# A mixture-of-experts block with a state-space mixer on one core: the second expert bias as two fp32r passes over stacked rounded and low parts, with new slots for the steps around it

## Chip, cores and metric

One core of a Trainium2 chip runs the whole kernel. The metric is device time in microseconds. Names of engines: TensorE (PE in the profile; PEld is its weight load), VectorE (DVE), ScalarE (ACT), GpSimd (POOL) and SyncE (SP), which here issues nearly all transfers.

## What is computed

The input is x of 8 sequences of 512 tokens with 128 features, all f32. The block is: half a feed-forward step, a mixer, half a feed-forward step again (with the same weights).

```python
x = x + 0.5 * ffn(layernorm(x))
x = x + mixer(layernorm(x))
x = x + 0.5 * ffn(layernorm(x))

def ffn(x):                                   # 64 routed experts of width 32, top 8; 2 shared of width 256
    probs = softmax(x @ router_w + router_b)
    tw, ti = top_k(probs, 8);  tw = tw / sum(tw)
    for each expert e:
        cw_e = sum(where(ti == e, tw, 0))
        acc += cw_e * (silu(x @ W1_e + B1_e) @ W2_e + B2_e)
    return acc + sum over shared experts of (silu(x @ SW1 + SB1) @ SW2 + SB2)
```

The part of the second bias, sum over e of cw_e * B2_e, is one matrix product: B2 (64 experts by 128 features) against the weights cw (64 experts by 512 tokens of a sequence). The mixer is a selective state-space layer: a projection to z, x, B, C and dt, a causal convolution of 4 taps, softplus of dt, a scan over time with 4 heads, a gate silu(z), an RMS norm and an output projection.

## The kernel before

**Runs and slots.** A run is the feed-forward step of one half for one sequence; there are 16 in the order of RUNS (line 42). All experts are computed for all tokens: the hidden width is cut into 20 blocks of 128, four shared (SHARED) and sixteen routed (four experts each). A slot n is one block, so run r starts at slot 20r and there are 320 slots. In slot n TensorE issues `up(n)` (line 360): three fp32r matmuls of 512 columns that make one product of rounded and low parts (w_hi by xn_hi, w_hi by xn_lo, w_lo by xn_hi; L375 to L377) into one of three PSUM banks up_ps. It waits for the bank to be read, which is three blocks back. ScalarE applies silu to the block (L543), VectorE multiplies routed blocks by the expert's weight (`gated`, L704), and three slots later TensorE issues `down` (line 379), an f32 matmul of 512 columns into acc_ps (L389, two records each in the profile). After the down of block 4 (`k == SHARED`) comes the second bias at L393, one f32 matmul of b2q against the run's weights.

**Steps.** Every other step is put into a slot by hand. A run's router has the steps of RT and ROUTER (lines 55 to 67), as offsets from the run's first slot; there are five sets: "first" (run 0), "alone" (runs 1, 2 and 15) and 0, 1, 2 for r % 3 of the others. A mixer has the offsets of MT, Z_AT, CHAN_AT (lines 74 to 80) from anchor 31 + 30b. The five engine programs walk the slots in order and issue what falls into each: the up or gating or silu of the block first, then mixers by sequence, then routers by run, and on TensorE the downs last. An engine issues in this order and waits on semaphores, so a step that waits holds all behind it. Three runs and two mixers take 60 slots, after which the pattern repeats.

**The router's chain.** For one run: stats and moments (VectorE), rstd (GpSimd, `scale_and_shift`, four small operations), xn (r_xn, ScalarE, L549), xnT (four transposes on TensorE into bank b, L357, and a copy to r_xT), xn_hi and xn_lo, logits (TensorE L408, VectorE), peak, shifted (GpSimd), exp (ScalarE), top and rest (VectorE), top_probs and cwq (GpSimd L942, L948), cwT (four transposes into bank b, copied by ScalarE to `weights` at L575), rows_out (SP, four transfers of 16 rows to gate_rows in DRAM), and one broadcast load of gates for each routed block (L317). The exps of routers with r >= 3 are put into two places where a mixer has loaded ScalarE's exp table anyway: `softplus_exps` and `decays`.

**cwq.** It holds the normalized weights with tokens on partitions, laid out as 4 groups of 32 columns, of which 16 are used; the rest is zeroed once (L1010). Its transpose has expert 4j+q on partition 32q+j, so each group of 16 rows goes out in a transfer of its own, and b2q has zero rows to match.

**The mixer steps the prediction speaks of.** seg_rhs (GpSimd, two operations of 1 us per tile, L960 and L962) makes the right-hand sides for seg (TensorE L466, L468, banks c, d, a, c); the banks are freed by the convolution's taps on VectorE (L801). pre makes tok and then dx_after, dx and skip on GpSimd (L974 to L978); main (L502 to L511) consumes them. rstd of a mixer's norm runs the same four GpSimd operations as a router's.

Of the kernel before, what the change touches and what calls it, by code (L numbers as in the profile page):

```python
# [11 lines left out]
P = 128  # L12
# [38 lines left out]
LAG = 3  # L51
W1_CHUNK = 4


RT = dict(rows_out=0, ffn_y=23, ffn_yT=24, store=33)
ROUTER = {
    "first": dict(stats=-20, moments=-18, rstd=-19, xn=-15, xnT=-12, xn_hi=-11, logits=-8, peak=-7, shifted=-9,
             exp=-7, top=-3, rest=-2, top_probs=-4, cwq=-3, cwT=3, rows_out=1),
    "alone": dict(stats=-19, moments=-17, rstd=-17, xn=-17, xnT=-14, xn_hi=-13, logits=-11, peak=-11, shifted=-8,
             exp=-10, top=-7, rest=-6, top_probs=-7, cwq=-5, cwT=-2),  # L60
    0: dict(stats=-19, moments=-17, rstd=-14, xn=-16, xnT=-14, xn_hi=-6, logits=-13, peak=-13, shifted=-12, exp=-11,
       top=-11, rest=-7, top_probs=-6, cwq=-3, cwT=-1),
    1: dict(stats=-16, moments=-16, rstd=-15, xn=-14, xnT=-12, xn_hi=-11, logits=-11, peak=-11, shifted=-11, exp=-9,
       top=-9, rest=-8, top_probs=-5, cwq=-4, cwT=-4),
    2: dict(stats=-29, moments=-29, rstd=-28, xn=-28, xnT=-25, xn_hi=-11, logits=-23, peak=-23, shifted=-22,
       exp=-21, top=-9, rest=-9, top_probs=-8, cwq=-7, cwT=-5),
# [7 lines left out]
Z_AT, Z_BANK = [3, 4, 9, 6], "daac"  # L74
Z_ORDER = [0, 1, 3, 2]
CHAN_AT, CHAN_BANK = [6, 10, 12, 13], "dcda"
SEG_BANK = "cdac"
MT = dict(stats=-6, moments=-6, rstd=-6, xn=-5, xnT=-1, xT_lo=-1, neg_abs=9, exp=10, softplus=10, time=10, sums=18,
     taps=[1, 2, 2], conv_silu=4, seg_rhs=[12, 12, 16, 17], seg=[15, 18, 18, 19], decays=18, pre=21, mix=21,
# [3 lines left out]
WT = dict(hi=[-15, -13, -13, -9, -9], lo=[-14, -12, -12, -8, -8], mixer=9, mixer_lo=10)  # L83
# [130 lines left out]
def tensors(nc, ctx):  # L214
# [23 lines left out]
    m.b2q = m.small[:, C_B2:C_WOUT]  # L238

    m.xn_hi, m.xn_lo = sb("xn_hi", [P, 2, SEQ], F32R), sb("xn_lo", [P, 2, SEQ], F32R)  # L240
    m.weights = sb("weights", [P, 2, SEQ])
# [13 lines left out]
    m.cwq = sb("cwq", [P, 2, TPB, 4, 32])  # L255
# [37 lines left out]
    "consts", "cwq_zeroed", "w1_hi", "w1_lo_dve", "w1_lo_pool", "win_hi", "win_lo", "a_exp", "a_neg", "half_sb2",  # L293
# [3 lines left out]
    "r_stats", "r_moments", "r_var", "r_neg_mean", "r_rstd", "r_shift", "r_xn", "r_xT", "xn_hi", "xn_lo", "weights",  # L297
# [47 lines left out]
def tensor_program(pe, nc, m, s):  # L345
# [33 lines left out]
    def down(n):  # L379
# [153 lines left out]
def scalar_program(act, nc, m, s, a):  # L533
# [19 lines left out]
    def router(r, rel):  # L553
# [19 lines left out]
        if rel == STEPS[r]["cwT"]:  # L573
# [3 lines left out]
            act.sem_inc(s["b_read"], 1)  # L577
        if rel == STEPS[r]["ffn_y"]:
# [84 lines left out]

    def win_hi():
# [10 lines left out]
    for n in range(-LEAD, SLOTS + TAIL):  # L675
# [417 lines left out]
```

## Time and profile before

| | |
|---|---|
| time, median of 3 runs (us) | 737.17 (737.14 to 737.51) |
| profiled execution (us) | 737.33 |
| its span, first to last instruction (us) | 735.6 |
| busy: TensorE / weight load | 711.7 (97%) / 478.3 |
| busy: VectorE / ScalarE / GpSimd | 444.0 (60%) / 456.1 (62%) / 267.6 (36%) |
| granted TensorE clock, mean | 0.994 |
| chain that ended last, by engine | PE 79%, POOL 9%, DVE 5%, ACT 4% |
| second bias, L393 | 32 records of 592 ns |
| transfers of gate_rows / of gates, us to landing | 1.7 / 3.5 |

The time is that of the device; the span leaves out some 1.7 us before the first and after the last instruction. Matmuls are pipelined and their ends are modelled, so the time that one takes is read from the start of one to the start of the next, or from the chain of waits, which does this. An engine's idle time costs only if the chain that ends last passes through it.

### The profile page before, as it was taken

The numbers are of one execution on the slowest core, as the hardware profiler recorded it, in microseconds if no ns is written. First come the engines' busy times: TensorE is split into PE (matmuls) and PEld (weight loads), VectorE is DVE, ScalarE is ACT, GpSimd is POOL, SyncE is SP. The second block draws the span as 40 slices with busy tenths as digits, with TensorE's granted clock in tenths as the row PEclk, the third lists the DMA queues.
The fourth block names the chain that finished last, engine by engine and source line by source line (L and its number), as shares of the span: only waits on it lengthen the run. The fifth ranks groups of instructions, "written<-read, shape, count | busy, mean of one in ns | idle before, by whom it ended". The sixth has DMA issues, their size and how long they took to land.

```text
span 735.6 us, 9947 instructions
## 1 busy us (share of the span) xinstructions
PE 711.7 (97%) x3024; PEld 478.3 (65%) x3024; DVE 444.0 (60%) x1177; ACT 456.1 (62%) x833; POOL 267.6 (36%) x460
## 2 busy tenths in 40 slices
PE   6999999998999999989999999899999999999997
PEld 5566656775676667656766676567666756676664
DVE  3354576568476766674865766567667575673433
ACT  5556676667656765776577556855775578345642
POOL 4212153426251553263423542544335344331100
PEclk9999999999999999999999999999999999999999
DMA  7433323222233222331422233323122323333343
GB/s 294 136 116 132 107 93 127 69 95 94 78 104 101 79 94 79 115 111 54 130 79 87 87 104 97 115 72 108 64 95 78 109 95 106 105 115 100 128 160 97
DMA packets 41413, 77.37 MB, mean 105 GB/s; under 512 B 5520, under 2 KB 5648, under 8 KB 40976
## 3 DMA queue, kind: packets, MB, share of 16 engines
q1 hardware_dynamic: 41072, 76.44, 31.6%
q8 instruction: 25, 0.41, 0.2%
q10 hardware_dynamic: 288, 0.29, 0.2%
q14 instruction: 28, 0.23, 0.1%
HBM read 72.51 MB, written 4.19 MB: 104 GB/s over the span
## 4 chain that ended last, share of the span: by engine, by line
PE 79%; POOL 9%; DVE 5%; ACT 4%; issue 1%; DMA 1%; SPq 0%; POOLq 0%; DVEq 0%; ACTq 0%
PE acc_ps L389 31%; PE up_ps L376 8%; PE up_ps L375 8%; PE up_ps L377 8%; PE d_ps L511 4%; PE b_ps L357 3%; POOL seg_hi L960 2%; POOL seg_lo L962 2%; PE acc_ps L393 2%; PE b_ps L408 2%; PE a_ps L502 2%; PE a_ps L493 2%; PE d_ps L507 1%; ACT L595 1%; PE c_ps L477 1%
## 5 line engine op out<-in xcount | busy, mean ns | idle before, releaser
L389 PE MATMUL acc_ps<-hidden,w 128*128 128x512 f32 x640 | 326.1, 596 | 0.0
L704 DVE TENSOR_TENSOR hidden<-up_ps,gates 128x512 f32<-128x512 f32 x256 | 173.9, 686 | 195.8 <-ACT up_ps L543 176.7
L543 ACT ACTIVATE up_ps<-up_ps,small 128x512 f32<-128x512 f32 x256 | 166.7, 658 | 180.9 <-PE up_ps L377 180.3
L375 PE MATMUL up_ps<-xn_hi,w_hi 128*128 128x512 f32 x320 | 245.0, 766 | 2.8 <-ACT hidden L543 2.1
L376 PE MATMUL up_ps<-xn_lo,w_hi 128*128 128x512 f32 x320 | 126.5, 395 | 0.0
L389 PEld LDWEIGHTS acc_ps<-hidden,w 128*128 128x128 f32 x640 | 110.8, 191 | 24.0 <-issue 9.2
L377 PE MATMUL up_ps<-xn_hi,w_lo 128*128 128x512 f32 x320 | 126.2, 394 | 0.0
L375 PEld LDWEIGHTS up_ps<-xn_hi,w_hi 128*128 128x128 f32 x320 | 60.5, 189 | 79.1 <-issue 58.0
L376 PEld LDWEIGHTS up_ps<-xn_lo,w_hi 128*128 128x128 f32 x320 | 60.7, 190 | 70.5 <-issue 70.0
L377 PEld LDWEIGHTS up_ps<-xn_hi,w_lo 128*128 128x128 f32 x320 | 60.2, 188 | 14.4
L543 ACT ACTIVATE hidden<-up_ps,small 128x512 f32<-128x512 f32 x64 | 43.1, 687 | 26.5 <-PE up_ps L377 25.8
L960 POOL TENSOR_TENSOR seg_hi<-dA_hi,upto 128x512 fp32r<-128x512 f32 x32 | 33.4, 1042 | 25.2 <-DVE dA_lo L791 25.2
L933 POOL TENSOR_TENSOR xn_lo<-r_xT,xn_hi 128x512 fp32r<-128x512 f32 x16 | 20.5, 1282 | 57.5 <-ACT xn_hi L564 57.4
L974 POOL TENSOR_TENSOR dx_after<-tok,dt_after 128x256 f32<-128x256 f32 x24 | 15.1, 628 | 70.8 <-ACT tok L648 70.6
L989 POOL TENSOR_SCALAR mean_sq<-sum_sq 128x1 f32<-128x1 f32 x32 | 7.2, 224 | 81.2 <-ACT square L655 80.8
L835 DVE TENSOR_TENSOR cb_mask<-tok,upto 128x128 f32<-128x128 f32 x32 | 16.2, 506 | 33.1 <-ACT tok L648 33.1
L801 DVE SCALAR_TENSOR_TENSOR gate_chan<-d_ps,small,gate_chan 128x511 f32<-128x511 f32 (+2 forms) x48 | 35.6, 742 | 0.6
L549 ACT ACTIVATE r_xn<-x_res,r_shift,r_rstd 128x128 f32<-128x128 f32 x64 | 26.3, 482 | 14.2 <-POOL r_shift L924 14.2
L511 PEld LDWEIGHTS d_ps<-dx,mix 128*128 128x128 f32 x256 | 33.3, 191 | 2.7 <-issue 1.3
L962 POOL TENSOR_TENSOR seg_lo<-dA_lo,upto 128x512 fp32r<-128x512 f32 x32 | 33.4, 1042 | 0.0
L511 PE MATMUL d_ps<-dx,mix 128*128 128x64 f32 x256 | 32.3, 269 | 0.0
L838 DVE TENSOR_TENSOR mix<-seg,cb_mask 128x512 f32<-128x512 f32 x32 | 29.5, 922 | 1.1
(184 smaller groups left out, 1087.5 us busy)
## 6 DMA issues: line engine op xcount, KB each, us to landing
gates<-gate_rows SPq DMA_DIRECT2D x256, 256.0 KB, 3.5
gate_rows<-weights SPq DMA_DIRECT2D x64, 32.0 KB, 1.7
out_x<-x_res SPq DMA_DIRECT2D x8, 256.0 KB, 3.6
x_res<-in_x SPq DMA_DIRECT2D x1, 1536.0 KB, 14.0
w<-in_w SPq DMA_DIRECT2D x1, 1280.0 KB, 10.4
gate_chan<-in_w SPq DMA_DIRECT2D x1, 1024.0 KB, 7.8
x_res<-in_x SPq DMA_DIRECT2D x2, 256.0 KB, 7.2
seg<-in_win SPq DMA_DIRECT2D x1, 386.0 KB, 10.8
```

The costliest lines, as they stand in the source:

```text
L375: nc.tensor.matmul(o, wh, m.xn_hi[:, r % 2, :], start=True, stop=False)
L376: nc.tensor.matmul(o, wh, m.xn_lo[:, r % 2, :], start=False, stop=False)
L377: nc.tensor.matmul(o, wl, m.xn_hi[:, r % 2, :], start=False, stop=True).then_inc(s["up_ready"], 1)
L389: nc.tensor.matmul(m.acc_ps[:, :], m.w2[:, k * P:(k + 1) * P], m.hidden[:, n % RING, :], start=k == 0, stop=k == BLOCKS - 1).then_inc(s["d ...
L511: last = nc.tensor.matmul(d_ps[:, h * HD:(h + 1) * HD], m.mix[:, t % 2, h, :], m.dx[:, t % 2, h * HD:(h + 1) * HD], start=True, stop=True)
L543: nc.scalar.activation(o if is_routed(n) else m.hidden[:, n % RING, :], o, ACT.Silu, bias=m.small[:, C_B1 + block_of(n):C_B1 + block_of(n) ...
L549: last = nc.scalar.activation(o[:, t, :], m.x[:, b, t * D:(t + 1) * D], ACT.Identity, bias=shift[:, t:t + 1], scale=rstd[:, t:t + 1])
L704: nc.vector.tensor_tensor(m.hidden[:, n % RING, :], m.up_ps[n % UP_BANKS][:, :], m.gates[:, g % GATE_RING, :], ALU.mult).then_inc(s["gated ...
L801: nc.vector.scalar_tensor_tensor(m.chan[:, c, back:], m.bank[bank][:, 0:SEQ - back], m.conv_w[:, c, TAPS - 1 - back:TAPS - back], m.chan[: ...
L838: nc.vector.tensor_tensor(m.mix[:, t % 2, :, :], m.seg[:, t, :, :], m.cb_mask[:, t % 2, :].unsqueeze(1).to_broadcast([P, NH, P]), ALU.mult ...
L960: nc.gpsimd.tensor_tensor(m.seg_hi[:, t, :, :], m.dA_hi[:, t, :].bitcast(F32).unsqueeze(2).to_broadcast([P, NH, P]), upto, ALU.mult)
L962: nc.gpsimd.tensor_tensor(m.seg_lo[:, t, :, :], m.dA_lo[:, t, :].bitcast(F32).unsqueeze(2).to_broadcast([P, NH, P]), upto, ALU.mult).then_ ...
```

## The change

The bias is split like the other fp32r operands. The kernel keeps B2 twice, one copy above the other (128 rows: 64 experts, and the same 64 again), rounds it to b2_hi once (ScalarE, in slot 0) and takes b2_lo = b2 - b2_hi (VectorE, slot 1). cwq holds the 64 weights twice as well, so its transpose gives the weights on partitions 0 to 63 and again on 64 to 127. ScalarE rounds all 128 rows to weights_r one slot after cwT, and VectorE replaces rows 64 to 127 by what the rounding left, one slot later. Two fp32r matmuls, b2_hi and b2_lo against weights_r, then give (hi + lo) times (hi + lo). They stand after the down of block 8 instead of block 4. The rows for the gates are now 64 neighbouring partitions and go out in one transfer. The zeroing of cwq goes. The slots of most router steps, and some of the mixer's, are new.

```diff
+B2_AT = SHARED + 4
-RT = dict(rows_out=0, ffn_y=23, ffn_yT=24, store=33)
+RT = dict(rows_out=0, ffn_y=23, ffn_yT=24, store=35)
 ROUTER = {
-    "first": dict(stats=-20, moments=-18, rstd=-19, xn=-15, xnT=-12, xn_hi=-11, logits=-8, peak=-7, shifted=-9,
-             exp=-7, top=-3, rest=-2, top_probs=-4, cwq=-3, cwT=3, rows_out=1),
-    "alone": dict(stats=-19, moments=-17, rstd=-17, xn=-17, xnT=-14, xn_hi=-13, logits=-11, peak=-11, shifted=-8,
-             exp=-10, top=-7, rest=-6, top_probs=-7, cwq=-5, cwT=-2),
-    0: dict(stats=-19, moments=-17, rstd=-14, xn=-16, xnT=-14, xn_hi=-6, logits=-13, peak=-13, shifted=-12, exp=-11,
-       top=-11, rest=-7, top_probs=-6, cwq=-3, cwT=-1),
-    1: dict(stats=-16, moments=-16, rstd=-15, xn=-14, xnT=-12, xn_hi=-11, logits=-11, peak=-11, shifted=-11, exp=-9,
-       top=-9, rest=-8, top_probs=-5, cwq=-4, cwT=-4),
-    2: dict(stats=-29, moments=-29, rstd=-28, xn=-28, xnT=-25, xn_hi=-11, logits=-23, peak=-23, shifted=-22,
-       exp=-21, top=-9, rest=-9, top_probs=-8, cwq=-7, cwT=-5),
+    "first": dict(stats=-19, moments=-15, rstd=-16, xn=-15, xnT=-13, xn_hi=-11, logits=-7, peak=-2, shifted=-8,
+             exp=-2, top=-2, rest=-2, top_probs=-7, cwq=3, cwT=3, rows_out=3),
+    "alone": dict(stats=-18, moments=-17, rstd=-16, xn=-16, xnT=-14, xn_hi=-10, logits=-13, peak=-10, shifted=-14,
+             exp=-8, top=-8, rest=-5, top_probs=-7, cwq=-4, cwT=-1),
+    0: dict(stats=-19, moments=-18, rstd=-19, xn=-16, xnT=-14, xn_hi=-5, logits=-13, peak=-13, shifted=-11, exp=-11,
+       top=-11, rest=-11, top_probs=-6, cwq=-3, cwT=-1),
+    1: dict(stats=-26, moments=-20, rstd=-21, xn=-18, xnT=-13, xn_hi=-12, logits=-10, peak=-10, shifted=-9, exp=-9,
+       top=-8, rest=-8, top_probs=-5, cwq=-5, cwT=-4),
+    2: dict(stats=-29, moments=-29, rstd=-27, xn=-27, xnT=-26, xn_hi=-16, logits=-23, peak=-23, shifted=-21,
+       exp=-21, top=-13, rest=-10, top_probs=-8, cwq=-7, cwT=-5),
 }
-Z_AT, Z_BANK = [3, 4, 9, 6], "daac"
+Z_AT, Z_BANK = [3, 4, 7, 6], "daac"
-CHAN_AT, CHAN_BANK = [6, 10, 12, 13], "dcda"
+CHAN_AT, CHAN_BANK = [7, 10, 12, 13], "dcda"
-MT = dict(stats=-6, moments=-6, rstd=-6, xn=-5, xnT=-1, xT_lo=-1, neg_abs=9, exp=10, softplus=10, time=10, sums=18,
-     taps=[1, 2, 2], conv_silu=4, seg_rhs=[12, 12, 16, 17], seg=[15, 18, 18, 19], decays=18, pre=21, mix=21,
+MT = dict(stats=-6, moments=-6, rstd=-6, xn=-4, xnT=-1, xT_lo=-2, neg_abs=7, exp=10, softplus=10, time=10, sums=18,
+     taps=[1, 2, 2], conv_silu=4, seg_rhs=[13, 17, 18, 18], seg=[17, 18, 18, 19], decays=18, pre=20, mix=21,
      main=23, y=23, state_dec=22, yT=27, rms=27, out=28)
-WT = dict(hi=[-15, -13, -13, -9, -9], lo=[-14, -12, -12, -8, -8], mixer=9, mixer_lo=10)
+WT = dict(hi=[-15, -13, -13, -9, -9], lo=[-14, -12, -12, -8, -8], b2=0, b2_lo=1, mixer=9, mixer_lo=10)
+for step in STEPS:
+    step.update(weights_hi=step["cwT"] + 1, weights_lo=step["cwT"] + 2)
...
-    m.cwq = sb("cwq", [P, 2, TPB, 4, 32])
+    m.cwq = sb("cwq", [P, 2, TPB, 2, E])
...
 def rows_out(r):
         sp.wait_ge(*done(s["weights"], r))
-        for q in range(EPB):
-            sp.dma_start(m.gate_rows[r % 2, q, :, :], m.weights[q * HE:q * HE + ROUTED, r % 2, :]
-                         ).then_inc(s["rows_out"], 16)
+        sp.dma_start(m.gate_rows[r % 2, :, :, :].rearrange("q j n -> (q j) n"), m.weights[0:E, r % 2, :]
+                     ).then_inc(s["rows_out"], 16)
...
-        if k == SHARED:
-            pe.wait_ge(*done(s["weights"], r))
-            nc.tensor.matmul(m.acc_ps[:, :], m.b2q, m.weights[:, r % 2, :], start=False, stop=False)
+        if k == B2_AT:
+            if r == 0:
+                pe.wait_ge(*done(s["b2_lo"], 0))
+            pe.wait_ge(*done(s["weights_lo"], r))
+            nc.tensor.matmul(m.acc_ps[:, :], m.b2_hi[:, :], m.weights_r[:, r % 2, :], start=False, stop=False)
+            nc.tensor.matmul(m.acc_ps[:, :], m.b2_lo[:, :], m.weights_r[:, r % 2, :], start=False, stop=False)
...
+        if rel == STEPS[r]["weights_hi"]:
+            nc.scalar.activation(m.weights_r[:, r % 2, :], m.weights[:, r % 2, :], ACT.Copy
+                                 ).then_inc(s["weights_hi"], 1)
...
+    def b2_hi():
+        act.wait_ge(s["small_in"], 16)
+        nc.scalar.activation(m.b2_hi[:, :], m.b2, ACT.Copy).then_inc(s["b2_hi"], 1)
...
+        if rel == STEPS[r]["weights_lo"]:
+            dve.wait_ge(*done(s["weights_hi"], r))
+            nc.vector.tensor_tensor(m.weights_r[E:, p, :], m.weights[E:, p, :], m.weights_r[E:, p, :].bitcast(F32),
+                                    ALU.subtract).then_inc(s["weights_lo"], 1)
...
+        if n == WT["b2_lo"]:
+            dve.wait_ge(*done(s["b2_hi"], 0))
+            nc.vector.tensor_tensor(m.b2_lo[:, :], m.b2, m.b2_hi[:, :].bitcast(F32), ALU.subtract
+                                    ).then_inc(s["b2_lo"], 1)
...
             for t in range(TPB):
                 last = nc.gpsimd.tensor_tensor(
-                    m.cwq[:, p, t, :, 0:E // 4], m.probs[:, p, t, :].rearrange("p (j q) -> p q j", q=4),
-                    m.top_inv[:, p, t:t + 1].unsqueeze(2).to_broadcast([P, 4, E // 4]), ALU.mult)
+                    m.cwq[:, p, t, :, :].rearrange("p u (q j) -> p u q j", q=EPB),
+                    m.probs[:, p, t, :].rearrange("p (j q) -> p q j", q=EPB).unsqueeze(1
+                                                                          ).to_broadcast([P, 2, EPB, ROUTED]),
+                    m.top_inv[:, p, t:t + 1].unsqueeze(2).unsqueeze(3).to_broadcast([P, 2, EPB, ROUTED]), ALU.mult)
...
-    nc.gpsimd.memset(m.cwq[:, :, :, :, :], 0.0).then_inc(s["cwq_zeroed"], 1)
-    pool.wait_ge(s["cwq_zeroed"], 1)
```

## Rows read from the trace of the kernel before

**Rows 1.** The page: busy us (share) of each engine; granted clock by slice, tenths.

```profile
PE 711.7 (97%) x3024; PEld 478.3 (65%) x3024; DVE 444.0 (60%) x1177; ACT 456.1 (62%) x833; POOL 267.6 (36%) x460
...
PEclk9999999999999999999999999999999999999999
```

**Rows 2.** Chain of waits near 31 us: start us, us, what it passed through.

```profile
30.84 0.86 PE acc_ps L393 x2
31.69 0.23 PE up_ps L375
```

**Rows 3.** Who waited for whom: total us, times, longest us.

```profile
PE b_ps L357 <- ACT r_xn L549: 8.1, 9, 3.6
...
PE b_ps L357 <- POOL cwq L948: 4.1, 5, 0.9
...
PE c_ps L466 <- DVE gate_chan L801: 1.9, 4, 0.5
...
PE a_ps L502 <- POOL dx_after L974: 1.2, 4, 0.5
```

**Rows 4.** Timeline of TensorE, slots 75 and 76: start, us, instruction, [idle before, releaser].

```profile
171.72 0.39 PE L377 MATMUL up_ps<-xn_hi,w_lo 128*128 128x512 f32 x1
172.74 0.63 PE L357 MATMUL b_ps<-ident,r_xn 128*128 128x128 f32 x4 [0.63 <-ACT r_xn L549]
...
175.45 0.50 PE L466 MATMUL c_ps<-seg_hi,after_r 128*128 128x512 f32 x1 [0.47 <-DVE gate_chan L801]
...
177.03 0.63 PE L357 MATMUL b_ps<-ident,cwq 128*128 128x128 f32 x4 [0.85 <-POOL cwq L948]
```

**Rows 5.** Chain of waits, 167 to 177 us.

```profile
167.27 0.52 DVE top L738 x4
167.79 0.78 DVE r_stats L718 x4
...
168.59 0.39 DVE r_moments L723 x4
...
174.90 0.69 POOL probs L942
...
175.73 1.17 POOL cwq L948 x4
```

**Rows 6.** Timeline of ScalarE near 171 us.

```profile
170.95 1.65 ACT L549 ACTIVATE r_xn<-x_res,r_shift,r_rstd 128x128 f32<-128x128 f32 x4 [1.80 <-POOL r_shift L924]
```

**Rows 7.** Timeline of GpSimd near 98 us and near 127 us.

```profile
98.09 1.04 POOL L962 TENSOR_TENSOR seg_lo<-dA_lo,upto 128x512 fp32r<-128x512 f32 x1
...
99.69 1.04 POOL L921 TENSOR_TENSOR r_rstd<-r_var,minus_half 128x4 f32<-128x4 f32 x1
...
126.88 1.11 POOL L921 TENSOR_TENSOR rstd<-var_eps,minus_half 128x4 f32<-128x4 f32 x1
...
128.28 0.61 POOL L974 TENSOR_TENSOR dx_after<-tok,dt_after 128x256 f32<-128x256 f32 x1
```

**Rows 8.** Timeline of VectorE near 96 us: the taps ahead of moments.

```profile
96.08 2.31 DVE L801 SCALAR_TENSOR_TENSOR gate_chan<-c_ps,small,gate_chan 128x511 f32<-128x511 f32 x3 [0.27 <-ACT gate_chan L637]
```

**Rows 9.** Groups of instructions: count | busy us, mean ns | idle before.

```profile
L976 POOL TENSOR_TENSOR dx<-tok,dt 128x256 f32<-128x256 f32 x32 | 23.6, 739 | 12.9 <-ACT tok L648 12.9
...
L948 POOL TENSOR_TENSOR cwq<-probs,top_inv 128x64 f32<-128x64 f32 x64 | 19.3, 335 | 1.7
...
L564 ACT ACTIVATE xn_hi<-r_xT 128x512 fp32r<-128x512 f32 x16 | 9.9, 621 | 0.1
```

**Rows 10.** Line L880 alone: ns min/median/max, first and last start us.

```profile
L880 DVE TENSOR_TENSOR w_lo<-gate_chan,w_hi x3: 693/693/1351, 7.6 to 13.0; 128x512 fp32r<-128x512 f32 x3
```

**Rows 11.** Chain of waits at the start, from the first run's weights to the first gates.

```profile
21.41 0.34 SPq L309
...
22.72 1.68 DMA gate_rows<-weights
...
24.41 3.76 DMA gates<-gate_rows
```

More of the change, by code:

```diff
@@ L237, in tensors @@
     m.router_w = m.small[:, C_RW:C_B2]
-    m.b2q = m.small[:, C_B2:C_WOUT]
+    m.b2 = m.small[:, C_B2:C_WOUT]
+    m.b2_hi, m.b2_lo = sb("b2_hi", [P, D], F32R), sb("b2_lo", [P, D], F32R)
     m.xn_hi, m.xn_lo = sb("xn_hi", [P, 2, SEQ], F32R), sb("xn_lo", [P, 2, SEQ], F32R)
-    m.weights = sb("weights", [P, 2, SEQ])
+    m.weights, m.weights_r = sb("weights", [P, 2, SEQ]), sb("weights_r", [P, 2, SEQ], F32R)
     m.gates = sb("gates", [P, GATE_RING, SEQ])
@@ L292 @@
     "rows_in", "small_in", "w1_shared_in", "w1_routed_in", "w2_in", "win_in", "x0_in", "x1_in", "x_in",
-    "consts", "cwq_zeroed", "w1_hi", "w1_lo_dve", "w1_lo_pool", "win_hi", "win_lo", "a_exp", "a_neg", "half_sb2",
+    "consts", "b2_hi", "b2_lo", "w1_hi", "w1_lo_dve", "w1_lo_pool", "win_hi", "win_lo", "a_exp", "a_neg", "half_sb2",
     "up_ready", "silu_done", "gated", "down_done", "ffn_y", "x_updated", "stored",
@@ L296 @@
     *[f"{bank}_{end}" for bank in "abcd" for end in ("ready", "read")],
-    "r_stats", "r_moments", "r_var", "r_neg_mean", "r_rstd", "r_shift", "r_xn", "r_xT", "xn_hi", "xn_lo", "weights",
+    "r_stats", "r_moments", "r_var", "r_neg_mean", "r_rstd", "r_shift", "r_xn", "r_xT", "xn_hi", "xn_lo", "weights", "weights_hi", "weights_lo",
     "logits", "peak", "shifted", "probs", "top", "rest", "top_sum", "top_inv", "top_probs", "cwq",
@@ L314, in gate_in @@
         if j == 0:
-            sp.wait_ge(s["rows_out"], (r + 1) * EPB * 16)
+            sp.wait_ge(s["rows_out"], (r + 1) * 16)
         sp.wait_ge(*done(s["gated"], g - GATE_RING))
@@ L413, in router @@
             pe.wait_ge(*done(s["cwq"], r))
-            transposed(b_ps, [m.cwq[:, r % 2, t, :, :].rearrange("p q j -> p (q j)") for t in range(TPB)],
+            transposed(b_ps, [m.cwq[:, r % 2, t, :, :].rearrange("p u e -> p (u e)") for t in range(TPB)],
                        s["b_ready"])
@@ L683, in scalar_program @@
                 w1_hi(c)
+        if n == WT["b2"]:
+            b2_hi()
         if n == WT["mixer"]:
@@ L1063, in packed @@
     win = np.concatenate([win[0:ZW], win[ZW + CB * P:], win[ZW:ZW + CB * P]], axis=0).T
-    b2q = np.zeros((4, 32, D), np.float32)
-    b2q[:, 0:E // 4] = f["b2"].reshape(E // 4, 4, D).transpose(1, 0, 2)
+    b2 = f["b2"].reshape(ROUTED, EPB, D).transpose(1, 0, 2).reshape(E, D)
     small = np.concatenate([
@@ L1068, in packed @@
         f["conv_w"].reshape(CB, P, TAPS).transpose(1, 0, 2).reshape(P, CB * TAPS),
-        f["router_w"], b2q.reshape(P, D), f["W_out"].reshape(D, 2, P).transpose(2, 1, 0).reshape(P, 2 * D)], axis=1)
+        f["router_w"], np.concatenate([b2, b2], axis=0), f["W_out"].reshape(D, 2, P).transpose(2, 1, 0).reshape(P, 2 * D)], axis=1)
     rows = np.concatenate([f["router_b"], f["dt_bias"], f["A_log"], f["D_param"]]).reshape(1, N_ROWS)
```

## The prediction

> **What bounds the kernel now.** I read the page first. TensorE is busy 97% of the span, VectorE 60%, ScalarE 62%, and TensorE's granted clock is nine tenths or more in every slice [rows 1], so nothing is to be had from the clock. A saving comes in two ways: less work on TensorE, or less of its idle time. Second, the chain of waits, because it prices one pass: the second bias, an f32 matmul of 512 columns at L393, holds TensorE for 0.86 us, an fp32r pass of 512 columns for 0.23 [rows 2]. Third, who waited for whom, for TensorE alone. Four waits matter: for r_xn, for cwq, for the taps that free bank c, and for dx_after [rows 3]. The first row holds a wait of 3.6 us at the start, the second one of some 0.8; what is left is 8.1 - 3.6 + 4.1 - 0.8 + 1.9 + 1.2 = 10.9 us in 20 waits. The view counts from the modelled end of the pass before, which is later than its cadence: at 172.74 it gives 0.63, but the pass before began at 171.72 and costs 0.23, so TensorE was free from 171.95 and lost 0.79 [rows 4]. With 0.15 more each, the 20 waits are 13.9 us, the most that a new layout can give in the steady part. Fourth, the timelines around these waits. The pattern repeats every 60 slots (three runs, two mixers), four times in all; I work out the first occurrence and multiply.
>
> **The second bias.** In 16 runs, one f32 matmul less and two fp32r passes more: 0.86 - 2 x 0.23 = 0.40 us each, 6.3 us in all. Nothing hides it: L393 stands between two other matmuls of a TensorE that is nearly always busy. Bounds: 0 if this fp32r form cost as much as f32, else 6.4; the up matmuls at L375 have the same form and size, so I take their price. From block 4 to block 8 it goes four slots later; its operands are then some seven slots old, so the added wait for weights_lo holds nothing back.
>
> **What its parts cost elsewhere.** Per run ScalarE gets one more copy of 128x512 (0.62 us, as L564 [rows 9]) and VectorE a subtraction of 64x512. The nearest row is L880 with 128x512: 0.69 us, once 1.35 [rows 10]; I take 0.69 and keep 1.35. Both engines are idle over a third of the span, and the reader comes seven slots later. Queued behind them are the block's silu and gating; TensorE feels these only when they fall three blocks behind, as there are three up banks. So I cost both at nothing; the cover is about a slot (0.70 + 0.86 = 1.56 us), and the price without it is rival 3. The 1.35 came while GpSimd ran. The Trainium skill (SBUF — State Buffer, "SBUF: two separate sides") says that a VectorE operation with two SBUF inputs and a GpSimd operation that reads SBUF shut each other out for a whole instruction. The row of L880 agrees with it; by that rule the subtraction takes the longer value wherever it meets GpSimd, which leaves the sum as it is and makes rival 3 the likelier. GpSimd's cwq doubles from 64 to 128 elements a piece: between 0.34 (64) and 0.74 (256, L976) lies 0.47 [rows 9], so four take 1.9 instead of 1.17 [rows 5]; +0.7 us, bounds 0 and +1.4. In the steady part this is ahead of its reader, as follows.
>
> **Slots 71 to 78 (163 to 181 us).** TensorE loses 0.79 before the transposes of run 5's r_xn (slot 75), 0.47 + 0.15 before the first seg, and 0.85 + 0.15 before run 4's cwT (slot 76) [rows 4]: 2.4 us. Behind it [rows 5] stands a chain that begins with ScalarE's block of slot 71 and the table load for softplus: VectorE's time steps, run 4's top, run 5's statistics and moments, rstd on GpSimd, then r_xn on ScalarE, which is idle 1.80 us ahead of it [rows 6]. On GpSimd two tiles of seg_rhs lie ahead of probs and cwq. The change puts top a slot later, behind the statistics; r_xn a slot later, so that ScalarE does the next block first; cwq a slot earlier with one tile of seg_rhs ahead of it; the first seg two slots later. New times, from the same end of slot 71's up: statistics at 167.27 instead of 167.79; moments end at 168.5; from there to r_xn it took 170.95 - 168.98 = 2.0, so r_xn runs from 170.5 to 172.1, and TensorE's transposes begin 0.14 later, at 172.3. But they also move a slot forward, to slot 74. TensorE reaches them at 171.95 - 1.56 + 0.47 (the second bias of run 3, now in slot 71) = 170.9, and loses 1.4. This is the part of the change that works against it. After that nothing is late: cwq ends at 170.4 + 2.0 (one tile [rows 7]) + 0.7 (probs) + 0.1 + 1.9 = 175.1; TensorE comes to cwT after 172.3 + 0.5 (transposes) + 0.86 + 1.56 + 0.70 = 175.9. A cwq at its upper bound ends at 175.8, just in time. Bank c is free long before slot 78. Gain 2.4 - 1.4 = 1.0, four times: 4.0 us. Bounds: 0, if r_xn comes at its old time one slot early, and 4 x 2.4 = 9.8.
>
> **Slots 42 to 47 (95 to 103 us).** Run 3's rstd stands on GpSimd behind two tiles of seg_rhs that end at 99.1 [rows 7], because VectorE's moments come after three taps [rows 8]. In the change moments follow one tap (96.08 + 0.77 + 0.4 = 97.2) and rstd precedes seg_rhs, so shift is there at 99.2 instead of 99.69 + 1.04 + 0.3 = 101.0. The wait before run 3's transposes, the other half of the first row of rows 3 (8.1 - 3.6 - 4 x 0.63 = 2.0, by starts 2.6), goes; what is late next is ScalarE's own order, a tap of chan ahead of r_xn, and that is 1 us ahead of TensorE. 2.6 us. The tiles of seg_rhs begin later for it, but their matmuls move two slots back.
>
> **Slots 55 to 58 (125 to 129 us).** dx_after of tile 1 waits on GpSimd behind the next mixer's rstd [rows 7]. With pre a slot forward both fall in slot 55, where the earlier mixer goes first, so TensorE's wait for dx_after goes: 1.2 by the view, 1.8 by starts [rows 3]. That rstd comes some 1 us later, its xn a slot later too, so ScalarE waits no longer for it than now.
>
> **The start.** The path to the first gated block goes through cwq (+0.7 here), then SP: the first issue ends at 21.75, the last transfer of four begins at 22.72 and takes 1.68; then the gates, 3.76 [rows 11]. One issue of 128 KB saves 1.0; its transfer lies between 1.68 (32 KB) and 3.76 (256 KB), by size 2.6. So -1.0 + 0.9 + 0.7 = +0.6 us, bounds -1.0 and +2.5. Of run 0's moved steps (peak, exp, top, cwq later, top_probs earlier) none passes another on its queue. b2_hi and b2_lo lie where ScalarE and VectorE wait for this path. The memset of cwq hid behind the first load.
>
> **The rest.** In runs 1, 2 and 15 cwT goes a slot later (1.56 us); one row transfer for four wins some 0.1, so the first gates come up to 1.5 us later, with three up banks ahead of TensorE. store goes two slots later on SP, behind two gate loads more; nothing waits for it but the end, and the last one has no gate load behind or ahead. The swaps of z and chan move TensorE's work between neighbouring slots.
>
> **Sum.** 6.3 + 4.0 + 2.6 + 1.8 - 0.6 = 14.1 us. The profiled execution took 737.33 (span 735.6 and 1.7 around it), 0.02% over the median of 737.17. Forecast 737.3 - 14.1 = 723.2 us.
>
> **Rivals.** (1) Only the passes count: the freed waits come back at the next late thing, as in slot 74. For it: the chains through the engines are as long as before, with one operation more on each of three engines. Against it: in slots 42 to 58 no chain ties the late step to TensorE's position. 737.3 - 6.3 + 0.6 = 731.6. (2) The fp32r form gives nothing, the layout does: 737.3 - 8.4 + 0.6 = 729.5. The rows of L375 speak against it. (3) Slower: the added copy and subtraction land where VectorE is behind already (slots 77 and 78 of every third run, and after the table loads of softplus and decay), and up waits for gating. If each of 16 runs paid 0.62 + 0.69 = 1.3 us, that is 21 against 14.1, so 744; it decides from 0.9 us a run. With 1.35 for the subtraction and two runs in three it is also 21. Against it: the share of idle time of both engines. (4) All idle time goes: 6.3 + 13.9 + 1.0 = 21.2, so 716.
>
> **How the numbers follow.** Forecast with its bounds (719.5 to 727.5): 0.60. Rival 1 (727.5 to 732.5): 0.22. Rival 2: 0.03. Rival 3: 0.07. Rival 4: 0.08. The range from 719 to 731.8 leaves out rivals 3 and 4 and the upper end of rival 1. A measurement here tells 0.2%, 1.5 us, from no change: faster 0.92, same 0.02, slower 0.06.
>
> **What would show it.** TensorE's busy time down by some 6 us and the passes of the second bias 0.23 apart; the waits for cwq gone but for the start; those for dx_after and bank c gone; a wait for r_xn of about 1.4 us by starts at four places, before the transposes in slot 74, and none in slot 46. It is wrong if TensorE waits for gating or silu where it has no such wait today, or if r_xn costs over 2.4 in slot 74.

## The result, and the profile after

The changed kernel takes 720.65 us (median of 4; 720.25 to 721.7), the kernel before 737.34 in the runs beside it: a ratio of 0.978, 95% interval 0.976 to 0.979. That is 16.7 us less, where the forecast was 14.1 less (723.2 us, range 719.0 to 731.8). The profiled execution took 720.33 us with a span of 718.6; before, 735.6. The spans differ by 17.0.

The page's busy time of the engines and granted clock by slice, which answer to [rows 1]:

```profile
PE 699.0 (97%) x3024; PEld 480.4 (67%) x3024; DVE 443.4 (62%) x1194; ACT 465.5 (65%) x850; POOL 268.6 (37%) x459
...
PEclk8999999999999999999999999999999999999999
```

TensorE is busy 12.7 us less, at the same share. Who waited for whom, TensorE alone, against [rows 3] (total us, times, longest us):

```profile
PE b_ps L360 <- ACT r_xn L555: 9.1, 5, 3.6
PE b_ps L360 <- POOL cwq L971: 1.5, 2, 1.2
PE b_ps L360 <- ACT ffn_y L591: 1.4, 2, 0.9
PE up_ps L378 <- ACT hidden L549: 1.4, 1, 1.4
PE up_ps L378 <- DVE hidden L719: 1.2, 1, 1.2
```

The waits for bank c and for dx_after have gone. Of those for cwq, the one at the start and a small one are left; of the nine for r_xn, the start and four. The waits for silu and gating stand once each, at the start. The four for r_xn stand before the transposes of slot 74, as this timeline of TensorE shows against [rows 4]:

```profile
166.32 0.40 PE L444 MATMUL a_ps<-xT_hi,wc_lo 128*128 128x512 f32 x1
168.07 0.63 PE L360 MATMUL b_ps<-ident,r_xn 128*128 128x128 f32 x4 [1.35 <-ACT r_xn L555]
...
171.65 0.60 PE L360 MATMUL b_ps<-ident,cwq 128*128 128x128 f32 x4
```

The pass at 166.32 costs 0.23, so TensorE was free from 166.55 and lost 1.5 us. In front of it stands ScalarE, in the chain of waits that answers to [rows 5]: from two table loads on it is never idle, and r_xn follows directly on a step of the mixer (before, ScalarE had been idle for 1.80 us there [rows 6]).

```profile
163.14 0.78 ACT gate_chan L646
163.92 0.55 ACT up_ps L549
164.47 0.55 ACT gate_chan L651
165.02 0.55 ACT up_ps L549
165.57 0.70 ACT gate_chan L646
166.27 0.01 issue
166.27 1.66 ACT r_xn L555 x4
```

The path that the prediction followed, through GpSimd, was no earlier: r_shift for the same r_xn ended at 166.24.

The second bias in the chain near 37 us: two passes of 0.23 where L393 took 0.86 [rows 2].

```profile
36.40 0.86 PE acc_ps L392 x2
37.26 0.23 PE acc_ps L398
37.49 0.23 PE acc_ps L399
```

**Where the time came from.** I read the start of the first up pass (L375 before, L378 after) of single slots off both timelines; the difference of the two starts is what the changed kernel has gained up to that slot. Its growth over a stretch of slots, added up over the periods of 60 slots, is what the stretch gave. The other columns are three of the kernels below, put in here because they belong side by side; all in us.

| slots (of each period) | forecast | changed | layout alone | passes alone | passes, narrow cwq |
|---|---|---|---|---|---|
| 0 to 20 | -0.6 + 0.4 | 1.0 | -0.5 | 0.3 | 1.6 |
| 25 to 45, 5 times | 5 x 0.40 = 2.0 | 1.1 | 0.1 | 0.0 | 0.0 |
| 45 to 55, 5 times | 2.6 + 2.0 | 5.5 | 3.2 | 2.0 | 1.9 |
| 55 to 65, 5 times | 1.8 | 1.6 | 2.1 | 0.2 | 0.0 |
| 65 to 80, 4 times | 4.0 + 1.6 | 6.5 | 3.2 | 1.2 | 3.3 |
| 80 to 85, 4 times | 0 | 0.8 | 0.8 | 0.0 | 0.0 |
| from 305 | 0.4 | 0.4 | 0.0 | 0.4 | 0.4 |
| sum | 14.2 | 17.0 | 8.8 | 4.0 | 7.3 |

Most places that repeat agree to some 0.1 us from one period to the next; slots 25 to 45 and 55 to 65 are exceptions. The start doesn't repeat: up pass 7 began between 28.3 and 29.6 us in eight profiles of kernels whose first steps are those of the changed kernel. The profile above has the earliest of them (28.31; the kernel before 29.00), so a part of its 1.0 us in slots 0 to 20 is luck, and differences between kernels are read from the slots behind 20.

### The profile page after: what moved, and what is told of

It is laid out like the page before. It is cut to its first block, busy times and chain, and to the rows that moved or that the text cites. A ratio compares the mean times of both kernels' runs of the same rounds, so it can differ in the third digit from the quotient of the medians.

```text
span 718.6 us, 9932 instructions
## 1 busy us (share of the span) xinstructions
PE 699.0 (97%) x3024; PEld 480.4 (67%) x3024; DVE 443.4 (62%) x1194; ACT 465.5 (65%) x850; POOL 268.6 (37%) x459
## 4 chain that ended last, share of the span: by engine, by line
PE 87%; ACT 6%; POOL 2%; DVE 2%; DMA 1%; issue 1%; DVEq 0%; POOLq 0%; ACTq 0%
PE acc_ps L392 35%; PE up_ps L379 9%; PE up_ps L378 9%; PE up_ps L380 9%; PE d_ps L517 4%; PE b_ps L360 3%; PE b_ps L414 2%; PE a_ps L499 2%; PE a_ps L508 1%; PE d_ps L513 1%; PE c_ps L483 1%; ACT r_xn L555 1%; ACT up_ps L549 1%; PE c_ps L360 1%; PE c_ps L484 1%
## 5 line engine op out<-in xcount | busy, mean ns | idle before, releaser
L549 ACT ACTIVATE up_ps<-up_ps,small 128x512 f32<-128x512 f32 x256 | 168.4, 661 | 185.5 <-PE up_ps L380 185.3
L378 PE MATMUL up_ps<-xn_hi,w_hi 128*128 128x512 f32 x320 | 240.4, 751 | 2.6 <-ACT hidden L549 1.4
L378 PEld LDWEIGHTS up_ps<-xn_hi,w_hi 128*128 128x128 f32 x320 | 60.8, 190 | 73.8 <-issue 54.6
L940 POOL TENSOR_SCALAR r_var<-r_moments 128x4 f32<-128x4 f32 x16 | 5.1, 316 | 68.6 <-DVE r_moments L738 68.5
L960 POOL TENSOR_TENSOR logits<-logits,peak 128x256 f32<-128x256 f32 x16 | 9.8, 613 | 53.1 <-DVE peak L749 53.1
L971 POOL TENSOR_TENSOR cwq<-probs,top_inv 128x128 f32<-128x128 f32 x64 | 27.4, 462 | 1.1
```

What stands on the lines that cost most here:

```text
L378: nc.tensor.matmul(o, wh, m.xn_hi[:, r % 2, :], start=True, stop=False)
L549: nc.scalar.activation(o if is_routed(n) else m.hidden[:, n % RING, :], o, ACT.Silu, bias=m.small[:, C_B1 + block_of(n):C_B1 + block_of(n) ...
L971: last = nc.gpsimd.tensor_tensor(m.cwq[:, p, t, :, :].rearrange("p u (q j) -> p u q j", q=EPB), m.probs[:, p, t, :].rearrange("p (j q) -> ...
```

## Experiments

**The two halves of the change, each alone.** The first keeps the changed computation and takes all slots from before; the second keeps the computation of before and takes all slots of the change.

The edit of the first, against the changed kernel, is the hunk of RT, ROUTER, Z_AT, CHAN_AT and MT of the change turned round; that of the second, against the kernel before, is the same hunk and nothing else. The place of the second bias (block 8 instead of 4) goes with the computation. Two lines of it stand for all:

```diff
-    2: dict(stats=-29, moments=-29, rstd=-28, xn=-28, xnT=-25, xn_hi=-11, logits=-23, peak=-23, shifted=-22,
+    2: dict(stats=-29, moments=-29, rstd=-27, xn=-27, xnT=-26, xn_hi=-16, logits=-23, peak=-23, shifted=-21,
...
```

> The changed computation (two fp32r passes, the copy and the subtraction, the 128-wide cwq, one transfer of rows) with every slot table of the kernel before. The prediction's theory adds its terms: 16 x 0.40 = 6.3 us less than before, 731 us (730 to 732.5), with the four waits of TensorE for r_xn, cwq, bank c and dx_after as long as before. Rival: the passes give their time back at the next late thing, since the same steps stay late; then 734 us or more, with longer waits for r_xn and cwq. Rival: the fp32r form gives nothing, 737 us.

> The computation of the kernel before (one f32 pass, 64-wide cwq, four transfers of rows) with every slot table of the changed kernel. The terms of the prediction give 4.0 + 2.6 + 1.8 = 8.4 us less than before, 729 us (727 to 730.5), with a wait for r_xn of about 1.2 to 1.5 us by starts at four places. If the layout pays only together with the cheaper passes, it is 733 us or more. If terms add, the gains of this kernel and of the one with the passes alone make up 16.7 us.

The passes alone took 733.84 us (ratio to before 0.995, 0.994 to 0.997), the layout alone 728.47 (0.987, 0.985 to 0.989). The layout gives 9.3 us behind slot 20 where 8.4 was forecast, with no help from the passes. The passes give 3.7 there, not 6. Together they give 16.0, which is 2.9 more than the two apart. The waits of TensorE with the passes alone say where the rest went:

```profile
PE b_ps L360 <- POOL cwq L971: 6.8, 5, 1.4
PE b_ps L360 <- ACT r_xn L555: 6.5, 9, 3.7
PE c_ps L472 <- DVE gate_chan L820: 1.9, 4, 0.5
PE a_ps L508 <- POOL dx_after L999: 1.6, 7, 0.2
```

The wait for cwq grew by 2.7, and dx_after is waited for at seven places instead of four. In the slots of before, cwq is the late step, and the change makes it longer.

**Is it cwq?** Two kernels take cwq's added time away, in the old slots and in the new.

```diff
-                    m.cwq[:, p, t, :, :].rearrange("p u (q j) -> p u q j", q=EPB),
+                    m.cwq[:, p, t, 0, :].rearrange("p (q j) -> p q j", q=EPB),
...
+    nc.gpsimd.memset(m.cwq[:, :, :, :, :], 0.0).then_inc(s["cwq_zeroed"], 1)
+    pool.wait_ge(s["cwq_zeroed"], 1)
```

> The changed computation in the slots of before, but cwq of 64 elements a piece as before, the other half left zero, so that the low part of the weights is missing in the second bias. The passes alone gained 4.0 us of 6.3. If the missing 2.3 us is cwq, which four times on GpSimd takes 0.53 us longer on the way to a TensorE that waits for it there (and once at the start), this kernel gains them: 731.3 us (730.3 to 732.3), with the wait for cwq 2 us shorter than with the passes alone. Rival: TensorE waits for something else there, 733 to 734.5 us.

> The changed kernel with cwq of 64 elements a piece, the other half left zero, so that the low part of the weights is missing in the second bias. The prediction says that cwq's added time is hidden in the new slots but for the start: 0.5 us less at the start, nothing later, 720.2 us (719.3 to 721). Rival: cwq still is on the path of four runs: 4 x 0.53 more, 718 us.

In the old slots the time fell to 730.44 us (ratio to before 0.990, 0.989 to 0.992). Behind slot 20 the gain of the passes rose from 3.7 to 5.7, all of it in slots 65 to 80, and the waits went back:

```profile
PE b_ps L360 <- ACT r_xn L555: 6.0, 9, 3.2
PE b_ps L360 <- POOL cwq L971: 4.1, 5, 0.9
```

In the new slots the same edit gave 719.44 us. Of that, 0.8 us lies behind slot 20, at two places late in the span (0.47 between slots 180 and 192, 0.45 between 260 and 280), and nothing in slots 65 to 80. So the new slots do hide cwq at the place that they were laid out for. In the old slots the runs that begin in slots 20, 80, 140 and 200 still give nothing. In slots 88, 148 and 208 TensorE, come earlier, waits for dx_after (0.22 us each by the view), where it did not wait before; the run of slot 20 loses its gain in slot 29, where the logits wait for ScalarE's copy r_xT (0.42).

**What a pass costs.**

```diff
             nc.tensor.matmul(m.acc_ps[:, :], m.b2_lo[:, :], m.weights_r[:, r % 2, :], start=False, stop=False)
+            nc.tensor.matmul(m.acc_ps[:, :], m.b2_lo[:, :], m.weights_r[:, r % 2, :], start=False, stop=False)
```

> The changed kernel with a third fp32r pass of the second bias (the pass with the low part is issued twice, so that part of the bias is added twice). If a pass costs 0.23 us and nothing hides it, as the prediction says, 16 x 0.23 = 3.7 us more: 724.4 us (723.5 to 725.5). Rival: part of it goes into the four waits of 1.5 us for r_xn, since those steps don't depend on TensorE: 3.7 less up to 4 x 3 x 0.23 = 2.8, so 721.6 us. Rival: the form costs as much as f32: 16 x 0.86, 734 us.

723.61 us, 3.0 more than the changed kernel. By the slots each pass first costs its 0.23; at slots 72 to 75 of each period it comes back, as TensorE then waits that much less for r_xn. Behind slot 20 that is 11 passes of 15: 11 x 0.23 = 2.5, as measured there. The price is right and "nothing hides it" is not quite.

**The copy and the subtraction.**

```diff
         if rel == STEPS[r]["weights_hi"]:
+            nc.scalar.activation(m.spare_hi[:, :], m.weights[:, r % 2, :], ACT.Copy)
...
             dve.wait_ge(*done(s["weights_hi"], r))
+            nc.vector.tensor_tensor(m.spare_lo[E:, :], m.weights[E:, p, :], m.weights_r[E:, p, :].bitcast(F32),
+                                    ALU.subtract)
```

> The changed kernel in which ScalarE's copy of the rounded weights and VectorE's subtraction of their low part are each done twice, the first time into tiles that nobody reads. The prediction costs both at nothing, so twice is nothing as well: 720.7 us (720 to 722). The rival that lets them land on the path pays up to 16 x (0.62 + 0.69) = 21 us: 742 us; if only one run in three pays, 727 us, with waits of TensorE for gating or silu.

721.99 us. Behind slot 20 the doubling costs 1.2 us, 0.4 between slots 45 and 48 and 0.7 between 90 and 100, and nothing in the later periods. So a second set is nearly free. Rival 3 would have paid 21 for one set of them.

**Two terms of the layout, put back one at a time.** In the changed kernel, moments and rstd of the runs of class 0 go back to their old slots, or pre goes back from slot 20 to 21.

```diff
-    0: dict(stats=-19, moments=-18, rstd=-19, xn=-16, xnT=-14, xn_hi=-5, logits=-13, peak=-13, shifted=-11, exp=-11,
+    0: dict(stats=-19, moments=-17, rstd=-14, xn=-16, xnT=-14, xn_hi=-5, logits=-13, peak=-13, shifted=-11, exp=-11,
```

```diff
-     taps=[1, 2, 2], conv_silu=4, seg_rhs=[13, 17, 18, 18], seg=[17, 18, 18, 19], decays=18, pre=20, mix=21,
+     taps=[1, 2, 2], conv_silu=4, seg_rhs=[13, 17, 18, 18], seg=[17, 18, 18, 19], decays=18, pre=21, mix=21,
```

> The changed kernel with moments and rstd of the runs of class 0 (3, 6, 9, 12) put back to the slots of before (-17 and -14), so that rstd stands on GpSimd behind the tiles of seg_rhs again. The prediction's term for slots 42 to 47 says 2.6 us lost: 723.3 us (722 to 724.5) with four or so waits for r_xn of about 0.65 us more. Rival: the two tiles of seg_rhs that start in slots 44 and 48 now leave GpSimd free at slot 46, so that nothing is lost: 720.7 us.

> The changed kernel with the first step of each mixer tile (pre) put back from slot 20 to slot 21. The prediction's term says that dx_after then waits on GpSimd behind the next mixer's rstd: 1.8 us lost, 722.5 us (721.5 to 723.5), in four waits of 0.3 to 0.45 us for dx_after. Rival: nothing, 720.7 us, as the next mixer's xn was put a slot later with it.

The first cost 3.65 us behind slot 20 (725.44 us; its start was late by 1.6), with nine waits for r_xn again. But it is no test of seg_rhs: the tiles of seg_rhs have moved, and GpSimd stands idle until the moments come, which on VectorE are behind three taps once more. GpSimd's timeline in the first period:

```profile
99.32 0.19 POOL L940 TENSOR_SCALAR r_var<-r_moments 128x4 f32<-128x4 f32 x1 [1.59 <-DVE r_moments L738]
```

So it shows the half of that term that lies on VectorE. The first period lost 1.7 us and each of the other three 0.55; why the first loses three times as much was not followed up. Putting pre back cost 26 us: 746.62, slower than the kernel before (ratio 1.012, 1.010 to 1.015). Who TensorE waited for with pre in slot 21:

```profile
PE a_ps L508 <- POOL dx_after L999: 17.5, 11, 2.7
```

GpSimd's timeline near one of the longest of these waits:

```profile
137.45 0.69 POOL L940 TENSOR_SCALAR r_var<-r_moments 128x4 f32<-128x4 f32 x1 [5.55 <-DVE r_moments L738]
...
139.74 0.61 POOL L999 TENSOR_TENSOR dx_after<-tok,dt_after 128x256 f32<-128x256 f32 x1
```

TensorE's timeline there:

```profile
140.50 0.99 PE L508 MATMUL a_ps<-dx_after,tok 128*128 128x256 f32 x2 [2.73 <-POOL dx_after L999]
```

And the table by stretch (stretch, its length, busy us of TensorE, its weight loads, VectorE, ScalarE, GpSimd; then the granted clock, the share of DMA, GB/s):

```profile
136.00:140.00 4.00, 1.77 (x6) 0.76 (x5) 2.01 (x8) 1.38 (x2) 2.33 (x5) 1.00 0.74 245
140.00:144.00 4.00, 3.50 (x14) 3.18 (x15) 0.45 (x2) 0.00 (x0) 2.07 (x4) 0.59 0.05 17
```

With pre in slot 21, dx_after of the third tile falls in slot 60; run 4's rstd stands in slot 59 since the change, and its moments, on VectorE, come only in slot 60. So GpSimd stood for 5.55 us at the head of its queue with dx_after behind it. By slots such a place costs 4.6 us, and another 1.7 go in slot 58, where TensorE waits for dx_after of the second tile; four times both are 25 of the 26. The move of pre and the new slot of class 1's rstd belong together, and the price of undoing the one is not the price at which I had put it. TensorE's clock adds to it: over the 4 us from 140 on the granted clock is 0.59, a mean of its two levels, 2.4 and 1.2 GHz.

**The same two moves, alone in the kernel before.**

```diff
-    0: dict(stats=-19, moments=-17, rstd=-14, xn=-16, xnT=-14, xn_hi=-6, logits=-13, peak=-13, shifted=-12, exp=-11,
+    0: dict(stats=-19, moments=-18, rstd=-19, xn=-16, xnT=-14, xn_hi=-6, logits=-13, peak=-13, shifted=-12, exp=-11,
...
-     taps=[1, 2, 2], conv_silu=4, seg_rhs=[12, 12, 16, 17], seg=[15, 18, 18, 19], decays=18, pre=21, mix=21,
+     taps=[1, 2, 2], conv_silu=4, seg_rhs=[12, 12, 16, 17], seg=[15, 18, 18, 19], decays=18, pre=20, mix=21,
```

> The kernel before with two moves of the change alone: the first step of each mixer tile (pre) in slot 20 instead of 21, and moments and rstd of the runs of class 0 (3, 6, 9, 12) in slots -18 and -19. The prediction's terms: 1.8 for dx_after and 2.6 for rstd ahead of seg_rhs, 733 us (732 to 734.5), the waits for dx_after gone and the wait for r_xn 2 us shorter. Rival: each move pays only with the others around it, as putting pre back in the changed kernel cost 26 us where its term says 1.8: 736.5 us or more, even slower than before.

735.05 us (ratio 0.997, 0.996 to 0.998), a gain of 2.6 behind slot 20 instead of 4.4. By slots, rstd gave 0.9 at slots 46 to 48, four times, 3.5 us in all. The waits for dx_after went too, for 0.5 at slot 59, but slot 60 and later ones took that and 0.9 more back, partly in a wait that the kernel before lacks, for VectorE to free bank a (DVEq L862):

```profile
PE b_ps L357 <- ACT r_xn L549: 7.0, 5, 4.4
...
PE a_ps L357 <- DVEq L862: 1.1, 4, 0.3
```

So without the other moves the move of pre lost 0.9 us, and dx_after's term pays only with the moves beside it, as in the changed kernel and in the layout alone.

**The order on GpSimd.**

```diff
-     taps=[1, 2, 2], conv_silu=4, seg_rhs=[13, 17, 18, 18], seg=[17, 18, 18, 19], decays=18, pre=20, mix=21,
+     taps=[1, 2, 2], conv_silu=4, seg_rhs=[12, 12, 16, 17], seg=[15, 18, 18, 19], decays=18, pre=20, mix=21,
```

> The changed kernel with seg_rhs and seg back in the slots of before, so that GpSimd forms two tiles of seg_rhs ahead of cwq instead of one. In the changed kernel cwq ends 1.0 us ahead of TensorE; one tile more takes 2.1 us, so TensorE waits 1.1 us for cwq in four runs, and the first seg waits for bank c again (0.6 us by starts): 4 x 1.1 to 4 x 1.7, 725 to 727.5 us. Rival: the order on GpSimd doesn't matter, since a wait of TensorE in front gives cwq its time: 720.7 to 722 us.

740.45 us, slower than before (ratio 1.004, 1.002 to 1.005), and by another way than I gave. The waits for cwq are those of the changed kernel; TensorE waits for r_xn. GpSimd's timeline:

```profile
166.96 1.04 POOL L987 TENSOR_TENSOR seg_lo<-dA_lo,upto 128x512 fp32r<-128x512 f32 x1
168.08 0.19 POOL L940 TENSOR_SCALAR r_var<-r_moments 128x4 f32<-128x4 f32 x1
```

TensorE's, at the transposes of slot 74:

```profile
171.76 1.09 PE L360 MATMUL b_ps<-ident,r_xn 128*128 128x128 f32 x4 [4.28 <-ACT r_xn L555]
```

The table by stretch:

```profile
168.00:170.00 2.00, 0.00 (x0) 0.00 (x0) 1.93 (x6) 0.04 (x1) 1.70 (x5) 0.85 0.24 78
170.00:176.00 6.00, 4.24 (x10) 2.92 (x11) 1.86 (x3) 3.58 (x8) 5.86 (x9) 0.50 0.29 89
```

The change had put run 5's rstd from slot 72 to 73, where both tiles of seg_rhs now go ahead of it. Everything behind, cwq too, is shifted together. And after 4.4 us without a matmul TensorE runs at a granted clock of 0.50, 1.2 GHz, until 176 us: from these transposes to the second down behind them it took 3.9 us (171.76 to 175.64), in the changed kernel 2.0 (168.07 to 170.10). A wait of this length is paid for a second time.

**The wait that was left, and a faster kernel.** The prediction put the four waits for r_xn down to the move of the transposes from slot 75 to 74.

The first edit puts them back; the second does that and moves the next two uses of bank b with them.

```diff
-    2: dict(stats=-29, moments=-29, rstd=-27, xn=-27, xnT=-26, xn_hi=-16, logits=-23, peak=-23, shifted=-21,
+    2: dict(stats=-29, moments=-29, rstd=-27, xn=-27, xnT=-25, xn_hi=-16, logits=-23, peak=-23, shifted=-21,
```

```diff
-       top=-8, rest=-8, top_probs=-5, cwq=-5, cwT=-4),
-    2: dict(stats=-29, moments=-29, rstd=-27, xn=-27, xnT=-26, xn_hi=-16, logits=-23, peak=-23, shifted=-21,
+       top=-8, rest=-8, top_probs=-5, cwq=-5, cwT=-3),
+    2: dict(stats=-29, moments=-29, rstd=-27, xn=-27, xnT=-25, xn_hi=-16, logits=-22, peak=-22, shifted=-21,
```

> The changed kernel with the transposes of r_xn of the runs of class 2 (runs 2 aside: 5, 8, 11, 14) put a slot later again, from slot 74 to slot 75, and nothing else moved. If the wait of some 1.5 us there is the price of that one move, as the prediction says, the four waits go: 4 x 1.5 = 6 us, 714.5 us (713.5 to 716). Rival: what stands behind it is late as well (cwT, the logits of the same run, or the seg of slot 78), so that TensorE waits there in its place; then 719 us or more, with a new wait of over 1 us in slots 75 to 78.

> On top of the transposes of r_xn in slot 75: the transposes of cwq of the runs of class 1 a slot later (77), and the logits of class 2 behind them (slot 78). With the transposes in slot 75 alone TensorE waited four times for ScalarE's copy r_xT to free bank b, 0.88 us each by starts. If that is the last late thing there, these four waits go: 3.5 us less than that kernel, some 715 us (714 to 716.5), no wait of TensorE in slots 72 to 79 but small ones. Rival: the gates of run 4 or the logits of run 5 come a slot later and bring a wait of their own: 718 us or more.

The first took 718.79 us: the waits for r_xn go, and 0.6 us a place is gained of 1.5. A new wait takes the rest. ScalarE is still behind and copies r_xT out of bank b late, so cwT in slot 76 finds the bank taken, in TensorE's timeline:

```profile
171.96 0.66 PE L360 MATMUL b_ps<-ident,cwq 128*128 128x128 f32 x4 [0.71 <-ACTq L568]
```

With cwT and the logits behind it a slot later as well, the time is 716.97 us (ratio to before 0.972, 0.970 to 0.973), 3.4 us less than the changed kernel by the slots behind 20. What is late next is again a use of bank b, now for the sums of the mixer, in the timeline of this kernel:

```profile
177.85 0.40 PE L462 MATMUL b_ps<-dA,upto 128*128 128x16 f32 x2 [0.31 <-DVE logits L744]
```

## Why the prediction came out as it did

The sign and the way were right: less work for TensorE and four kinds of waits gone, one new wait of 1.4 us forecast at four places and 1.5 found. By the spans the sum was 2.9 us short, by the medians 2.6, and several steps missed.

- **The second bias (6.3).** The price of a pass, 0.23, holds. "Nothing hides it" failed for the runs that begin in slots 20, 80 and so on: the stretch 25 to 45 gave 1.1 of 2.0. Set against the layout alone, the first period gives its 0.4 in full. In slots 90, 150 and 210 some 0.2 is lost each time, as TensorE, come earlier, finds bank a not yet freed by VectorE for the transposes of a mixer's xn; in slot 275 0.45 is lost to a wait for cwq, which the narrow cwq takes away.
- **Slots 42 to 47 (2.6).** The right wait, and its size holds (0.66 a place by starts). The term missed what follows it: in slot 47 TensorE lost another 0.2, as the logits there wait for ScalarE's copy r_xT, and this goes too. The layout alone gives 3.2 in slots 45 to 55, the two moves alone 3.5 at slots 46 to 48. Of the two reasons given, moments behind the taps is shown by putting them back; seg_rhs ahead of rstd was not tried by itself.
- **Slots 55 to 58 (1.8).** 1.6 to 2.1, about as forecast, but I treated it as a term that stands by itself. It doesn't: without the moves beside it it lost 0.9, and undone it cost 26.
- **Slots 71 to 78 (4.0, with 1.6 for the passes).** 6.5 came, 1.64 a place instead of 1.4. The new wait was sized well (1.5 for 1.4), and cwq ended 0.9 us ahead of its reader (170.78 against 171.65), 0.8 forecast. What was mis-sized is the loss of the kernel before. From start to start TensorE lost 2.8 us there and not 2.4: the matmuls behind the three waits start late too, by 0.2 in all, and 0.14 is lost at L493 in slot 71. With the wait of 1.5 and the pass, 2.8 - 1.55 + 0.40 = 1.65. The layout alone gave only 0.8 a place, as its wait is 2.0 (169.12 and 0.23 for the pass, to 171.33):

```profile
169.12 0.40 PE L438 MATMUL a_ps<-xT_hi,wc_lo 128*128 128x512 f32 x1
171.33 0.63 PE L357 MATMUL b_ps<-ident,r_xn 128*128 128x128 f32 x4 [1.82 <-ACT r_xn L549]
```

  With the bias at block 8, TensorE comes to slot 71, where ScalarE's chain begins, 0.86 earlier, and to the transposes only 0.40 earlier, so that its wait there shrinks by 0.46. The two traces agree with that; the place of the bias was not moved by itself. That the move to slot 74 "works against it" holds, but its price is 0.6 a place and not 1.4, as bank b is late in slot 76 without it.
- **The start (-0.6).** All three terms were off, and the same way. One issue saved 1.3 us instead of 1.0, the transfer of 128 KB took 2.31 instead of 2.6, and cwq took 0.5 more instead of 0.7. They sum to a gain of 0.1 and not a loss of 0.6. The rest of the 0.7 by which this profile is earlier at up pass 7 is no term of the sum: cwq began 0.2 earlier and the gates took 3.40 instead of 3.76. This is the chain of the changed kernel, against [rows 11]:

```profile
18.62 1.71 POOL cwq L971 x4
...
21.76 2.31 DMA gate_rows<-weights
24.09 3.40 DMA gates<-gate_rows
```

  The Trainium skill (DMA: Bandwidth & Descriptors, "Anatomy of one DMA — SWDGE (gpsimd) path") fits a transfer that GpSimd issues by a fixed 2.0 us and its bytes over 436,000. For 128 KB that is an estimate of 2.3, as found here on SP's queue; for 32 KB it is 2.1, where [rows 11] show 1.68.
- **Costed at nothing.** Slots 80 to 85 give 0.8 that no term foresaw. It belongs to pre: it comes with the two moves alone (0.7) and goes when pre is put back (0.8). The copy and the subtraction took 0.62 and 0.69, as forecast; that they are free is not measured by taking them away, but doubling them cost 1.2 in all.
- **TensorE's busy time** fell by 12.7, not by some 6: the layout alone takes 6.3 off it (705.4), the passes alone 5.3 (706.4). No matmul is gone in the layout alone, so this number holds a part of the waits: the pass ahead of a wait stands as 0.39 where it costs 0.23. The sign was too coarse for one term.
- **Rivals.** Rival 1 fell with the layout alone, which gave 9.3 us with no help from the passes. What it warned of came to the other half: with the passes alone more than a third of their gain came back as waits. Rival 2 fell with the pass of 0.23, rival 3 with the doubled copies, rival 4 with the four waits that are left before slot 74.

## What to carry to other kernels

A shorter matmul is worth its difference only where the step that is late next hangs on TensorE's own position: in the old slots the passes gave 5.7 us, and 3.7 when the same edit made a late GpSimd step 0.5 us longer. Price a layout as a whole and in its own state: a move worth 2 us by the waits of before lost 0.9 without the moves beside it, and cost 26 us when it was taken out of the finished layout. When a wait is moved off, look at once at the next use of the same bank, since two small moves together gave 3.4 us where the first alone gave 2.4.

## What the hardware showed beside it

**Who waits at the shared port.** The prediction expected the subtraction to take the longer value wherever it meets GpSimd. In the changed kernel all 16 took the same, the lines of L765 and L940 (ns min/median/max) being:

```profile
L765 DVE TENSOR_TENSOR weights_r<-weights,weights_r x16: 687/689/691, 29.1 to 681.4; 64x512 fp32r<-64x512 f32 x16
L940 POOL TENSOR_SCALAR r_var<-r_moments x16: 192/193/687, 5.9 to 649.8; 128x4 f32<-128x4 f32 x16
```

At four places the subtraction had just begun when GpSimd's r_var came (135.74 us against 135.80), and it was r_var that took 0.69 instead of 0.19. The Trainium skill (SBUF — State Buffer, "SBUF: two separate sides") says that whichever begins first keeps the ports for its whole instruction; the trace agrees, and I had applied only one half of it. The same shows at the start: r_shift on GpSimd took 0.20 us in the changed kernel, where it began at 7.57, ahead of a VectorE subtraction at 7.60, and 0.62 before, where it began behind one (7.73 against 7.59). No edit decides which comes first: in the eight profiles with the changed start it took 0.20 three times and 0.51 to 0.75 five times. Up pass 7 began at 28.3 to 28.5 us in the three and at 28.8 to 29.6 in the five, so this is likely one reason why the start varies.

**The clock after a wait.** After the waits of 1.5 us in slot 74 the granted clock stays at 1.00. After those of 2.9 us and 4.4 us in the two slowest kernels it is at 0.59 and 0.50 in the stretch that follows. At 0.50 an fp32r pass took 0.43 us from start to start (174.78 to 175.21, in the kernel with seg_rhs put back) instead of 0.23.
